# Loading the first weight unit ahead of the tokens, regrouping the fourth tile, and computing low halves on GpSimd

## What was changed

SyncE waits for the first raw weight unit before it issues any token load, and stores the first own half after the load of tile 7 instead of before it. On VectorE the low half of tile 3 now comes before the scale of tile 4, and on ScalarE the high half of tile 3 comes before the normalising of tile 4. The subtraction that makes `hl` moves from VectorE, where it sat inside or after the ternary work, to GpSimd, just ahead of each add of squares.

```diff
@@ -291,10 +291,11 @@
                         e.dma_start(out=xop[1, 2 * half + f, :, :, k, 256 * part:256 * part + 256],
                                     in_=bnc[:, k, 8 * f:8 * f + 8, :]).then_inc(s_pst, 16)
 
+
+            e.wait_ge(s_raw[0], 16)
             for t in range(8):
                 load_x(t)
-                if t == 6:
-                    store_own(0)
+            store_own(0)
             for t in range(8, 16):
                 load_x(t)
                 if t == 8:
@@ -379,8 +380,15 @@
                 src = w1d[8 * c + i, :, :] if i < 8 else w2d[8 * c + i - 8, :, :]
                 e.dma_start(out=raw[u % RR][:], in_=src).then_inc(s_raw[u % RR], 16)
 
+            def square_low(n):
+                c, i, th = UP[n]
+                t = slice(512 * th, 512 * th + 512)
+                e.wait_ge(s_hi, n + 1)
+                e.tensor_tensor(hl[:, i, t], gt[n % 2][:], hh[:, i, t], ALU.subtract).then_inc(s_lo, 1)
+
             def add_q(n):
 
+                square_low(n)
                 th = UP[n][2]
                 before = [k for k in range(n) if UP[k][2] == th]
                 e.wait_ge(s_q, n + 1)
@@ -669,11 +677,9 @@
                     e.wait_ge(s_lnh, 4 * t + q + 1)
                     e.tensor_tensor(lo, b4(ln_bank(t, q)), hi, ALU.subtract).then_inc(s_lnl, 1)
 
-            def ternary(u, between=None):
+            def ternary(u):
 
                 if u >= NUNIT:
-                    if between:
-                        between()
                     return
                 a, n = quarters(u)
 
@@ -719,12 +723,6 @@
                     else:
                         e.wait_ge(s_dn, 32 * (v0 // 16) + 4 * (v0 % 16 - 8) + 4)
                 e.tensor_tensor(v(trn[u % RT]), v(pos), bc(sc), ALU.mult).then_inc(s_trn, 1)
-
-            def square_low(n):
-                c, i, th = UP[n]
-                t = slice(512 * th, 512 * th + 512)
-                e.wait_ge(s_hi, n + 1)
-                e.tensor_tensor(hl[:, i, t], gt[n % 2][:], hh[:, i, t], ALU.subtract).then_inc(s_lo, 1)
 
 
             def prep_add(n, q):
@@ -774,41 +772,26 @@
             scale(3)
             low(2)
             stats(4)
+            low(3)
             scale(4)
-            low(3)
             ternary(1)
             stats(5)
             low(4)
             scale(5)
-            square_low(0)
             stats(6)
             low(5)
             scale(6)
-            square_low(1)
             stats(7)
             low(6)
             scale(7)
             low(7)
             ternary(2)
-            square_low(2)
-            square_low(3)
             for u in range(2, NUNIT):
-                ns = up_groups(u) if is_up(u) else []
                 if u in LNP:
                     stats(LNP[u])
                     scale(LNP[u])
-                units = made_in(u)
-                if len(units) == 2 and ns:
-                    ternary(units[0], lambda: square_low(ns[0]))
-                    ternary(units[1], lambda: square_low(ns[1]))
-                elif len(units) == 2:
-                    ternary(units[0])
-                    ternary(units[1])
-                elif ns:
-                    ternary(units[0], lambda: square_low(ns[0]))
-                    square_low(ns[1])
-                else:
-                    ternary(units[0])
+                for v in made_in(u):
+                    ternary(v)
                 if u in LNP:
                     low(LNP[u], (0, 1))
                 if u - 1 in LNP:
@@ -1039,8 +1022,8 @@
             high(1)
             normalise(3)
             high(2)
+            high(3)
             normalise(4)
-            high(3)
             square(0)
             high(4)
             normalise(5)
```

## What the kernel has to compute

```python
def ternary(w, group=64):                  # w in bf16, groups of 64 along a row
    scale = clip(mean(abs(wg)), 1e-8)
    return clip(round(wg / scale), -1, 1) * scale

xn = layernorm(x)                          # no gain, no bias
# attention branch: 64 heads of 32, linear, relu on q and k
q, k, v = split(xn @ w_qkv.T)
out = (v_pad k^T) q, divided by its last row + 1e-15
att = out @ w_proj.T + b_proj
# feed-forward branch, hidden size 8192
h  = square(relu(xn @ ternary(W_fc).T))
hn = h * rsqrt(mean(square(h)) + eps)
y  = x + att + hn @ ternary(W_proj).T
```

## Baseline

| what | value |
|---|---|
| median of the runs | 3847.17 us |
| profiled execution, its own time | 3847.63 us |
| span of its slowest core (of all cores: 3835.0 to 3845.8) | 3845.8 us |
| TensorE (PE) busy | 3733.6 us, 97% of the span |
| VectorE (DVE) busy | 2495.7 us, 65% |
| ScalarE (ACT) busy | 875.1 us, 23% |
| GpSimd (POOL) busy | 778.9 us, 20% |
| a raw weight unit, issue to landing, median of 64 | 8.6 us |
| GpSimd add of squares (L389), mean of 128 | 1621 ns |
| VectorE low half of squares (L727), min / median / max of 128 | 676 / 693 / 1793 ns |

### One profiled run, no edit

One profiled execution on the slowest core, in us unless ns is written; L12 is line 12 of the kernel. 1 busy time (PEld: TensorE's weight loads), 2 busy tenths in 40 slices (PEclk: granted clock), 3 DMA queues, 4 the chain that ended last, 5 costly groups with the idle time before them and its releaser, 6 DMA issues.

```text
span 3845.8 us, 48428 instructions; the slowest of 8 cores (3835.0 to 3845.8 us)
## 1 busy us (share of the span) xinstructions
PE 3733.6 (97%) x17860; PEld 1729.3 (45%) x17860; DVE 2495.7 (65%) x2828; ACT 875.1 (23%) x1459; POOL 778.9 (20%) x758
## 2 busy tenths in 40 slices
PE   4989999999999999999999999999999999999999
PEld 3434444444444444444444444444444444444444
DVE  6898988989999999979344443444334345566232
ACT  4322323232231323223211211221221111111000
POOL 0211224545454554453200000000000000000000
PEclk8999999999999999999999999999999999999999
DMA  6445394856749385563833324323422231112332
GB/s 177 93 111 131 60 145 81 140 91 106 120 72 158 61 132 99 90 102 63 192 129 134 151 88 154 132 110 132 153 89 106 105 130 44 44 44 94 129 129 77
DMA packets 135047, 422.77 MB, mean 110 GB/s; under 512 B 10784, under 2 KB 43680, under 8 KB 119456
## 3 DMA queue, kind: packets, MB, share of 16 engines
q0 software_dynamic: 60160, 201.35, 27.3%
q1 hardware_dynamic: 74656, 218.32, 17.9%
HBM read 377.69 MB, written 109.05 MB: 127 GB/s over the span
## 4 chain that ended last, share of the span: by engine, by line
PE 82%; DVE 8%; DVEq 6%; issue 2%; DMA 1%; ACT 1%; POOL 0%; ACTq 0%; SPq 0%; POOLq 0%
PE pb L593 10%; PE pb L595 10%; PE pb L594 10%; PE pb L528 9%; PE pb L529 9%; PE pb L511 7%; PE pb L512 7%; PE pb L635 6%; PE pb L636 6%; PE pb L637 6%; DVEq L695 3%; DVEq L712 2%; DVE pos L713 1%; DVE s L693 1%; DVE hl L727 1%
## 5 line engine op out<-in xcount | busy, mean ns | idle before, releaser
L528 PE MATMUL pb<-hh,trn 128*128 128x512 bf16 x2048 | 779.0, 380 | 34.9 <-DVE hl L727 26.1
L511 PE MATMUL pb<-xnh,trn 128*128 128x512 bf16 x2048 | 778.5, 380 | 9.0 <-DVE xnl L670 8.7
L529 PE MATMUL pb<-hl,trn 128*128 128x512 bf16 x2048 | 779.0, 380 | 0.0
L512 PE MATMUL pb<-xnl,trn 128*128 128x512 bf16 x2048 | 778.4, 380 | 0.0
L593 PE MATMUL pb<-wo,xo 128*128 128x512 bf16 x1792 | 679.9, 379 | 3.2 <-DVE wo L761 3.2
L594 PE MATMUL pb<-wo,xo 128*128 128x512 bf16 x1792 | 679.9, 379 | 0.0
L595 PE MATMUL pb<-wo,xo 128*128 128x512 bf16 x1792 | 679.8, 379 | 0.0
L693 DVE TENSOR_REDUCE s<-raw 128x256 f32<-128x2048 bf16 (+1 forms) x128 | 471.2, 3681 | 21.7 <-DMA raw<-w1d 13.5
L528 PEld LDWEIGHTS pb<-hh,trn 128*128 128x128 bf16 x2048 | 200.9, 98 | 280.7 <-issue 44.3
L511 PEld LDWEIGHTS pb<-xnh,trn 128*128 128x128 bf16 x2048 | 200.8, 98 | 253.0 <-issue 12.9
L512 PEld LDWEIGHTS pb<-xnl,trn 128*128 128x128 bf16 x2048 | 200.8, 98 | 242.6 <-issue 2.5
(11 more groups left out here) (127 smaller groups left out, 4555.4 us busy)
## 6 DMA issues: line engine op xcount, KB each, us to landing
xo<-xop SPq DMA_DIRECT2D x56, 2048.0 KB, 7.8
acc<-stg POOLq DMA_DIRECT2D x256, 256.0 KB, 5.6
raw<-w1d POOLq DMA_DIRECT2D x64, 512.0 KB, 8.6
raw<-w2d POOLq DMA_DIRECT2D x64, 512.0 KB, 6.2
wr<-wkv POOLq DMA_DIRECT2D x16, 2048.0 KB, 8.4
wqr<-wqd POOLq DMA_DIRECT2D x32, 1024.0 KB, 5.2
bgx<-xop SPq DMA_DIRECT2D x16, 1024.0 KB, 14.2
xop<-bgo SPq DMA_DIRECT2D x16, 1024.0 KB, 6.6
```

Source lines behind the costliest of these rows:

```text
L511: e.matmul(pb[n % 3][:], w[:, k, :], xnh[:, k, t], start=(k == 0), stop=False)
L512: r = e.matmul(pb[n % 3][:], w[:, k, :], xnl[:, k, t], start=False, stop=(k == 15))
L528: e.matmul(pb[3 + k % 3][:], lhs, hh[:, j, t], start=(j == 0), stop=False)
L529: r = e.matmul(pb[3 + k % 3][:], lhs, hl[:, j, t], start=False, stop=(j == 7))
```

## On the chip

New time over old: 0.9935, so faster.

The changed kernel takes 3818.85 us (median of five runs, 3817.23 to 3821.38). Against the kernel before, the ratio is 0.9935, with a 95% interval of 0.9914 to 0.9957: shorter by 25 us, by the interval 17 to 33 us. Some executions of these kernels ran with the cores of a die at a lower clock, and the ratios and the times given with the experiments leave them out, so that of five runs of before in this comparison (median 4096.72 us) only those of 3841.58 and 3847.17 us count. The profiled execution took 3818.82 us, with spans of 3804.5 to 3817.1 us by core, where before had 3835.0 to 3845.8.

A forecast was written before the change was run, and what follows sets the result against it. TensorE, busy for 97% of the span, was taken as the bound, so only its waits could be won back. The terms 6 + 3.5 + 22 + 3 + 3, about 37 us, gave 3811 us, range 3793 to 3836.

The forecast's parts named there:

- five terms: TensorE's waits at the start and in the eight chunks: 6 + 3.5 + 22 + 3 + 3, about 37 us to win.
- The moved subtraction: Low halves of the squares: with the subtraction on GpSimd, about 22 of TensorE's 26.1 us of waits go.
- The earlier start: Kernel start: first raw unit ahead of the tokens wins some 6 us, the low half of tile 3 another 3.5.
- Two terms of 3 us each: TensorE: 3 us back of 8.9 behind ScalarE's copies, 3 more from a better granted clock with fewer gaps.
- most of this goes, about 22 us: TensorE's 26.1 us of waits for low halves, 17.3 at the first down group: about 22 us won.
- 6 and 3.5 us forecast: Start: first matmul some 6 us earlier through the first raw unit; first group 3.5 more through tile 3's low half.
- nothing else is moving: Start: why the first raw unit, ahead of the tokens, should land at about 7 us, under the 8.6 us median.
- GpSimd as carrier: Up units: GpSimd can carry four operations, about 8 us of roughly 14 us; background sums add 3 to 4.
- The fear that GpSimd falls behind in units with double sums: Up units: holds ScalarE's squares, then TensorE, 1 to 2 us in each of 64 units; about 3890 us; slower 0.04.

## Afterwards

### Why the prediction was right on the direction and too large in size

The forecast was about 36 us off, to 3811 us; 25 us came off. The direction and the places were right; four of its five terms were too large. The moved subtraction was to bring 22 us, and alone it brought 17.5 at the last matmul, as the mean of six cores. The earlier start was to bring 9.5, and alone it brought 7.4. Two terms of 3 us each, for ScalarE's copies and for a better clock, brought nothing that can be seen in the sum.

**The main cause of the gain.** TensorE gets past tile 8, whose transposes follow the first two down groups, when VectorE lets it. VectorE's stretch of work from the ternary work of weight unit 2 to the statistics of tile 8 fell from 119.3 to 106.3 us on core 1 when the squares' low halves went to GpSimd (12.8 us of subtractions and 6.5 us of waits for squares went, 6.3 us came back in slower instructions, less overlap and short gaps), and it began 7.6 us earlier. The sum, 20.7 us, is how much earlier the transposes of tile 8 come on that core (223.46 to 202.79 us). In the mean of six cores the last matmul comes 17.5 us earlier with the moved subtraction alone, 7.4 with the earlier start alone, and 25.2 with both. Of the 17.5 us, 8.3 are there at the start of the second chunk; the other 9.2 come after it, where the smaller waits of TensorE for low halves are gone.

**The step that failed: "most of this goes, about 22 us".** The forecast took the 26.1 us that TensorE waited for low halves as time to be won, 17.3 of it at the first down group; its 22 us leave about 13 for that place if the 8.8 of the later chunks all go. The wait of 17.3 us did go, entirely. But it had hidden the fact that VectorE, with the ternary work of unit 10 and then the statistics of tile 8, was still behind: TensorE ran two down groups further and waited 8.3 us for tile 8. With the subtraction moved and the start left as it was, the gain was 17.3 us at the first down group, 11.5 at tile 8, 9.2 after the matmuls that ran there at the lower clock, and 8.3 at the second chunk. So the term for this place should have been what VectorE is relieved of by tile 8, 13.5 us on core 1 and 11.5 in the mean, less what the new wait costs through the clock, and not TensorE's wait. That VectorE's work is the cause was tested: with the subtraction of the two comparisons left out of nine weight units VectorE came to tile 8 13.3 us earlier still, the wait vanished on every core and the kernel took 3809.8 us, against 3818.85; with tile 8 merely put ahead of unit 10 the wait vanished at tile 8 and one of 8.8 us came at tile 9.

**The later chunks.** Each had a smaller wait for a low half, together 8.8 us on core 1 from the second chunk on, and there the forecast held: from the third to the eighth chunk the changed kernel wins 8.5 us more, and with the subtraction moved alone 9.0. TensorE waits for nothing else from VectorE in these six chunks (the next such wait stands at the start of the attention part), so what was removed there was won.

**The start: 6 and 3.5 us forecast, 4.0 and 3.9 measured on core 1.** The 3.5 us for the low half of tile 3, put right behind the statistics of tile 4, came out right. The first raw unit was guessed to land at 7 us, 5.4 us after its issue at 1.56, because "nothing else is moving"; VectorE started on it at 9.50, 7.9 us after the issue, hardly less than the median of 8.6 us among other transfers. The row gave the better estimate. That an early shift is carried to the end was right: 7.4 of 8.0 us, with the earlier start alone.

**The two terms of 3 us.** Neither size was worked out from a row, and together they are half of what is missing. The better granted clock came at the first down group, where TensorE now stays at full speed (on core 1 the shift grows from 26.9 to 28.2 us there). But the new wait at tile 8 brings the clock down to 0.51 from 198 to 208 us, the lower of its two levels: the wait takes the shift to 20.7 us, and the slower matmuls behind it take it to 17.9. Of the 8.9 us behind ScalarE's copies, read from core 1 alone, 7.0 stayed there; on the other cores they were 0.2 to 2.9 us before and 1.2 to 7.2 us after. Why they grew is open. With the earlier start alone, where GpSimd has no subtraction to do, they were 0 to 11.5 us, so the moved subtraction is not needed for it.

**GpSimd as carrier.** The fear that GpSimd falls behind in units with double sums did not come true: TensorE's waits hold none for GpSimd but one of 0.6 us on each of three cores, in the first chunk. The price of sharing is small: VectorE's comparisons, 1.22 us alone, took 2.15 and 2.28 us beside GpSimd's subtraction and add (189.55 to 192.91 us), and in the stretch up to tile 8 the two comparisons, the subtraction and the product cost 51.6 us in 36 instructions, against 48.3 before. The Trainium skill warns of this on the page "Perfetto Trace Analysis" (Optimizing Scalar/DVE Operations): the two engines share a read port, "so offloading operations between those two might not help". Here it helped, since 13 us net came off VectorE. The Trainium skill's page "SBUF — State Buffer" (SBUF: two separate sides) calls that port an exclusive lock held for a whole instruction; the nearly doubled comparisons agree with that, but no run here separates it from other kinds of sharing.

### What to carry to other kernels

When a wait of the bottleneck engine is caused by a helper that is behind with a queue of serial work, price its removal by the work taken off the helper up to the next thing the bottleneck needs from it, not by the length of the wait, and count what a wait that is left costs in clock; subtracting the start times of the same instruction in two traces shows at once where a gain is given back. Reordering a helper without slack moves the wait, while taking work off it, or starting its whole chain earlier, is carried through for the most part. Read small waits on all cores before counting on them.

### What the runs showed of the hardware that had not been expected

A load of one raw weight unit with only two small loads of constants beside it on its core was usable 7.9 us after its issue; beside six token tiles it took 11.9 us, and among the kernel's usual transfers 8.6 us (median). Most of its time is thus not the company of other transfers of its own core; what the other cores' loads add, no run separates.

GpSimd's subtraction took 1.15 to 2.08 us in the first chunk, 1.41 us on average over the kernel; VectorE's had taken 0.68 to 1.79 us. The move cost GpSimd 180 us of busy time, took 46 us of busy time off VectorE (2495.7 to 2449.5), and paid all the same.

In one run of the variant that does the statistics of tile 8 ahead of weight unit 10, TensorE of cores 0 and 1 worked from 240 to 400 us almost without a wait at a mean granted clock of 0.82, and of 0.81 in each 20 us from 260 to 400, where the two levels show elsewhere as 0.50 and 1.00; the other cores had 0.99 to 1.00. This made those two cores the slowest, and what brought it about is open.
